# Second layer of a graph attention kernel: branch order on TensorE, one earlier start on ScalarE, another way through the last rows

### Which function is being tuned?

```python
def _L1_gnn_ref(x, adj_matrix, W, a):          # layer 0: the same with slope 0.2
    h = x @ W
    f1, f2 = h @ a[:64, 0], h @ a[64:, 0]
    e = jax.nn.leaky_relu(f1[:, None] + f2[None, :], 0.01)
    e = jnp.where(adj_matrix > 0, e, MASK_FILL)
    attention = jax.nn.softmax(e, axis=1)
    return jax.nn.elu(attention @ h)

h = jnp.maximum(_layernorm(x, axis=-1), 0.0)
x = x + _L0_gnn_ref(h, adj, L0_gnn_W, L0_gnn_a)
h = jnp.maximum(_layernorm(x, axis=-1), 0.0)
x = x + _L1_gnn_ref(h, adj, L1_gnn_W, L1_gnn_a)
```

### What was edited?

TensorE's test is turned round, so that the narrow branch stands first in its code and the wide one behind it. On ScalarE the later sets move into both branches. In set 0, ScalarE's group 6 (the seventh) waits until all parts of the values are scaled, and no longer until their low parts are finished; that wait moves to group 1 of set 1. For the last set, in the narrow branch, ScalarE copies each bank's low parts, scaled, into the row buffer (`last_rows`), where VectorE did it, and VectorE adds the high parts, and multiplies and adds each row tile by itself (`last_banks`), where stage 0 of `finish_rows` took all 8 at once.

```diff
@@ -253,6 +253,9 @@
         group_used = sem("group_used")
         row_done = sem("row_done")
         low_read = sem("low_read")
+        last_low = sem("last_low")
+        last_high = sem("last_high")
+        last_total = sem("last_total")
         opening_ready = sem("opening_ready")
         bank_read = sem("bank_read")
         mean_read = sem("mean_read")
@@ -487,7 +490,7 @@
                         cut(3 * v + 2, steep_wide[:, here, 1, 0:F], part_scratch[:, 0], 1.0)
                         cut(3 * v + 3, shallow_values[:, here, 0, 0:F], part_scratch[:, 1], 1.0 / LO)
 
-                    def group_signs(S, g):
+                    def group_signs(S, g, narrow=True):
                         if opens(S) and g < 2:
                             pass
                         elif opens(S) and g < 6:
@@ -495,9 +498,11 @@
                         else:
                             act.wait_ge(group_used, SWEEP * S + g - 3)
                         if opens(S) and g == 6:
+                            act.wait_ge(part_scaled, (2 if narrow else 3) * VALUE_PARTS)
+                            act.wait_ge(mean_summed, 2)
+                        if isinstance(S, int) and S == 1 and g == 1:
                             act.wait_ge(values_ready[0], 2 * VALUE_PARTS)
                             act.wait_ge(values_ready[1], 2 * VALUE_PARTS)
-                            act.wait_ge(mean_summed, 2)
                         act.nop(nofuse=True)
                         slab = shallow_slab(S, g).bitcast(I8)
                         for b in range(GB - 1 if by_vector(S, g) else GB):
@@ -519,7 +524,7 @@
                         act.wait_ge(thr_rows_ready, 2)
                         act.wait_ge(thr_loaded[0], 32)
                         for g in range(SWEEP):
-                            group_signs(0, g)
+                            group_signs(0, g, narrow)
                             if narrow and g in (1, 3, 5):
                                 cuts_narrow((g + 1) // 2)
                         for c in range(1, CHUNKS):
@@ -527,16 +532,33 @@
 
                     act.wait_ge(flag_ready, 2)
                     is_narrow = act.value_load(flag[0:1, 1:2])
+                    def later_supers():
+                        for S in range(1, SUPERS):
+                            for g in range(SWEEP):
+                                group_signs(S, g)
+                                if g == 6:
+                                    ends_of(S - 1)
+
+                    def last_rows():
+                        act.wait_ge(ends_ready, SUPERS - 1)
+                        for r in range(ROWS):
+                            if r < ROWS - 1:
+                                act.wait_ge(row_done, (ROWS - 1) * (SUPERS - 1) + r + 1)
+                            else:
+                                act.wait_ge(group_used, SWEEP * SUPERS)
+                            src = banks[r][:, 0:2 * PARTS * C1].rearrange("p (w t c) -> p w t c", w=2, t=PARTS)
+                            nc.scalar.activation(ends[:, r], src[:, :, 1, :], ACT.Copy, scale=1.0 / LO
+                                                 ).then_inc(last_low, 1)
+
                     with act.If(is_narrow == 1):
                         first_super(True)
+                        later_supers()
+                        last_rows()
+                        ends_of(SUPERS - 1)
                     with act.Else():
                         first_super(False)
-                    for S in range(1, SUPERS):
-                        for g in range(SWEEP):
-                            group_signs(S, g)
-                            if g == 6:
-                                ends_of(S - 1)
-                    ends_of(SUPERS - 1)
+                        later_supers()
+                        ends_of(SUPERS - 1)
                     continue
 
                 def signs(k, c):
@@ -823,10 +845,10 @@
 
                     pe.wait_ge(flag_ready, 2)
                     is_narrow = pe.value_load(flag[0:1, 1:2])
-                    with pe.If(is_narrow == 0):
+                    with pe.If(is_narrow == 1):
+                        run(True)
+                    with pe.Else():
                         run(False)
-                    with pe.Else():
-                        run(True)
                     continue
 
                 def pack_chunk(k, c, side):
@@ -1206,6 +1228,30 @@
                             to, of = ends[:, r, 1, :], banks[r][:, low:low + C1]
                         nc.vector.tensor_tensor(to, to, of, ALU.add).then_inc(bank_read, 1)
 
+                    def last_banks():
+                        S = SUPERS - 1
+
+                        def first_half(r):
+                            src = banks[r][:, 0:2 * PARTS * C1].rearrange("p (w t c) -> p w t c", w=2, t=PARTS)
+                            dve.wait_ge(last_low, r + 1)
+                            nc.vector.tensor_tensor(ends[:, r], ends[:, r], src[:, :, 0, :], ALU.add
+                                                    ).then_inc(bank_read, 1)
+
+                        def second_half(r):
+                            k = S * ROWS + r
+                            dve.wait_ge(bank_read, ROWS * S + r + 1)
+                            nc.vector.tensor_scalar(ends[:, r, 1, :], ends[:, r, 1, :], scale_c[:, k:k + 1], None,
+                                                    ALU.mult).then_inc(last_high, 1)
+                            dve.wait_ge(last_high, r + 1)
+                            nc.vector.scalar_tensor_tensor(ends[:, r, 0, :], ends[:, r, 0, :], scale_a[:, k:k + 1],
+                                                           ends[:, r, 1, :], ALU.mult, ALU.add
+                                                           ).then_inc(last_total, 1)
+
+                        for r in range(ROWS):
+                            first_half(r)
+                            second_half(r)
+                        dve.wait_ge(last_total, ROWS)
+
                     def read_banks(S, narrow):
                         read_low(S, 0, narrow)
                         for r in range(ROWS):
@@ -1214,8 +1260,8 @@
                             read_high(S, r, narrow)
                         dve.wait_ge(bank_read, ROWS * S + ROWS)
 
-                    def finish_rows(S, stage):
-                        at = [(0, 3, 7, 9, 10)[stage]]
+                    def finish_rows(S, stage, skipped=0):
+                        at = [(0, 3, 7, 9, 10)[stage] - skipped]
 
                         def then(ins):
                             at[0] += 1
@@ -1334,9 +1380,12 @@
                         else:
                             with dve.Fori(1, SUPERS) as S:
                                 one_super(S)
-                        read_banks(SUPERS - 1, narrow)
-                        for stage in range(5):
-                            finish_rows(SUPERS - 1, stage)
+                        if narrow:
+                            last_banks()
+                        else:
+                            read_banks(SUPERS - 1, narrow)
+                        for stage in range(1 if narrow else 0, 5):
+                            finish_rows(SUPERS - 1, stage, 3 if narrow else 0)
 
                     dve.wait_ge(flag_ready, 2)
                     is_narrow = dve.value_load(flag[0:1, 1:2])
```

### What did one profiled run look like?

How to read it: one execution, slowest core, us unless ns; L and a number is a source line. 1 busy time by engine, 2 the same in 40 slices (tenths; PEclk the granted TensorE clock), 3 DMA queues, 4 the chain that set the end, 5 groups by cost and what they waited for, 6 DMA issues and landing times. The chain is left out here.

```text
span 1361.9 us, 64690 instructions
## 1 busy us (share of the span) xinstructions
PE 1264.0 (93%) x25186; PEld 1242.3 (91%) x25186; DVE 1202.3 (88%) x3453; ACT 1162.9 (85%) x1288; POOL 412.6 (30%) x775
## 2 busy tenths in 40 slices
PE   8599999999999999999999868799999999898986
PEld 7599999999999999999999757799898989898986
DVE  3988988888888888888888779799999999999997
ACT  4688888888888888888887378899999999999990
POOL 2146656556555555655555000000000000000000
PEclk9699999999999999999999879899999999999999
DMA  8679999999999999999999030000000000000001
GB/s 192 188 131 199 202 192 204 207 201 191 209 200 200 203 200 203 200 200 198 203 203 191 15 126 2 9 2 18 2 18 2 18 2 18 2 18 2 18 2 26
DMA packets 114998, 157.23 MB, mean 115 GB/s; under 512 B 45952, under 2 KB 46336, under 8 KB 114880
## 3 DMA queue, kind: packets, MB, share of 16 engines
q0 software_dynamic: 74224, 136.09, 55.2%
q1 hardware_dynamic: 40080, 17.38, 5.0%
q10 hardware_dynamic: 576, 2.10, 0.4%
HBM read 285.48 MB, written 4.26 MB: 213 GB/s over the span
## 5 line engine op out<-in xcount | busy, mean ns | idle before, releaser
L550 ACT ACTIVATE sign<-thresholds,s_row 128x2048 bf16<-128x2048 f32 x256 | 512.2, 2001 | 38.6 <-PE pack L843 37.7
L384 POOL DMA_DIRECT2D adj_in<-in_adj x512 | 290.3, 570 | 152.4 <-PE pack L843 90.2
L857 PE MATMUL acc_steep<-steep_values,work 128*128 128x130 f16 x4096 | 281.9, 220 | 6.7 <-DVE work L1449 5.0
L857 PE MATMUL acc_shallow<-shallow_values,work 128*128 128x130 f16 x4096 | 281.2, 220 | 1.5 <-issue 1.5
L843 PE MATMUL pack<-powers,adj_in 128*128 128x8 bf16 x4096 | 265.2, 166 | 11.3 <-issue 8.0
L843 PE MATMUL pack<-powers,sign 128*128 128x8 bf16 x4096 | 264.6, 166 | 0.3 <-issue 0.3
L843 PEld LDWEIGHTS pack<-powers,adj_in 128*128 128x128 bf16 x4096 | 246.4, 96 | 10.8 <-issue 10.7
L857 PEld LDWEIGHTS acc_steep<-steep_values,work 128*128 128x128 fp8e4 x4096 | 241.5, 97 | 9.0 <-issue 6.1
L504 ACT ACTIVATE adj_in<-thresholds,s_row 128x1024 int8<-128x1024 f32 x234 | 245.0, 1135 | 1.9 <-PE turn L785 1.9
L857 PEld LDWEIGHTS acc_shallow<-shallow_values,work 128*128 128x128 fp8e4 x4096 | 242.0, 98 | 1.7 <-issue 1.6
L504 ACT ACTIVATE work<-thresholds,s_row 128x1024 int8<-128x1024 f32 x226 | 237.1, 1135 | 7.0 <-issue 4.1
(11 more groups left out here) (262 smaller groups left out, 2013.5 us busy)
## 6 DMA issues: line engine op xcount, KB each, us to landing
adj_in<-in_adj POOLq DMA_DIRECT2D x512, 256.0 KB, 7.4
thresholds<-threshold SPq DMA_DIRECT2D x16, 512.0 KB, 7.5
packed_adj<-in_x_turned ACTq DMA_DIRECT2D x4, 512.0 KB, 5.9
x_in<-in_x SPq DMA_DIRECT2D x64, 32.0 KB, 5.2
x_after_layer<-x_out SPq DMA_DIRECT2D x64, 32.0 KB, 4.1
sign<-x_after_layer SPq DMA_DIRECT2D x8, 256.0 KB, 2.9
out_x<-sign SPq DMA_DIRECT2D x8, 256.0 KB, 2.7
adj_in<-x_after_layer POOLq DMA_DIRECT2D x2, 512.0 KB, 7.7
```

What stands on the lines that cost most here:

```text
L384: pool.dma_start(adj_in[:, slot, :], adj[rows_of_k, c * CHUNK:(c + 1) * CHUNK]).then_inc(adj_loaded[slot], 16)
L550: nc.scalar.activation(sign[:, slot:slot + 2, :].rearrange("p a b -> p (a b)"), thresholds[:, c * CHUNK:(c + 2) * CHUNK], ACT.Sign, bias=s ...
L857: mm = pe.matmul(acc[w][:, 0:values.shape[2] * C1], work[:, w, b, :], values[:, b, :, :].rearrange("p t c -> p (t c)"), start=(b == 0), st ...
```

### What were the times without the change?

| | us |
|---|---|
| median of 3 runs (lowest, highest) | 1372.5 (1368.71, 1372.64) |
| the profiled execution, its time | 1363.61 |
| the profiled execution, its span | 1361.9 |
| busy, TensorE matmuls (PE) | 1264.0 (93%) |
| busy, VectorE (DVE) | 1202.3 (88%) |
| busy, ScalarE (ACT) | 1162.9 (85%) |
| TensorE waits for the steep matrix, 905 to 1345 us | 21.9 in 34 waits |
| ScalarE waits for TensorE, 905 to 1345 us | 4.3 in 5 waits, none before 1189 |
| VectorE waits for ScalarE's signs, 905 to 1345 us | none listed |

### What happened to the run time?

Change in run time: -0.68%.

| | before | after |
|---|---|---|
| median, us (7 runs each) | 1371.31 | 1360.35 |
| lowest to highest, us | 1366.82 to 1372.64 | 1354.88 to 1365.89 |
| ratio, 95% interval | | 0.9932 [0.9909, 0.9955] |
| profiled execution: time, span | 1363.61, 1361.9 | 1359.11, 1357.4 |

The account below looks back on a forecast made before the run. From about 905 us VectorE and TensorE were taken to set each other's pace. The opening's 8 us plus 1.5 us at the end make 9.5 us less, 1363.0; the forecast was 1363.5 us, range 1358.5 to 1369.0.

Parts of the forecast that it names:

- The far jump: Second layer's opening, TensorE: the gap after the flag is a jump to a far branch; without it the sum starts about 5 us earlier.
- From the sum to ScalarE: Second layer's opening: VectorE's 5.56 us wait nearly goes, ScalarE's 3.44 us slab wait goes too; 4 us off ScalarE's path.
- Group 6: Set 0, ScalarE: the 4.14 us idle until the last low parts are written goes, since scaling is long done by then.
- both parts: Second layer's opening: TensorE's earlier sum and ScalarE's earlier start add up to 8 us, as ScalarE's signs limit VectorE until set 1.
- The end: After the last matmul: last bank's first read to stage 1 falls from 2.95 us to 1.4, so 1.5 us less.
- The small terms: Last bank to stage 1: copy about 0.3, add 0.28, two operations about 0.2 each, 0.1 between them; 1.4 us.
- the new copy: Last bank to stage 1: ScalarE's copy of 130 columns takes about 0.3 us.
- the two short operations: Last bank to stage 1: two short operations take about 0.2 us each.
- the gaps between dependent operations: Last bank to stage 1: 0.1 us between the operations.
- should reach the end whole: From about 905 us on: what the second layer's opening saves, 8 us, arrives at the kernel's end undiminished.
- the way to a slower kernel that was named: TensorE, started earlier and fed in shorter bursts, loses its clock for two groups and more; near 1380 us; chance of slower 0.03.

### Why was the prediction right, and the step that missed?

**The main cause.** The kernel is 0.68% faster by the measured ratio (0.9932 [0.9909, 0.9955]; the medians are 1371.31 and 1360.35 us) because the opening of the second layer lost two waits that lay one behind the other on ScalarE's path, one behind TensorE's late sum over the nodes and one of 4.14 us before group 6: at the end of set 0 the work stands 8.11 us earlier, counted from the moment at which the flag is written. The new end gives 1.8 us more, and about 1.0 us is given back on the way.

**The far jump.** It was predicted that TensorE's gap between the flag and the sum over the nodes, which the trace puts down to no awaited event, is the jump over the wide branch, and that turning the order round starts the sum about 5 us earlier. It was the jump: with the order alone turned round the sum began 0.68 us after the flag instead of 6.86, and with the wide branch's code left out and the jump kept it began after 0.95. The gain was 6.2 us rather than 5. The reading left out one thing: the loads of the thresholds, 4 MB that SyncE issues just then, lengthen it. With seven of the eight held back the sum after the same far jump began 4.76 us after the flag. In all four traces with the far jump the sum begins 2.4 us after a 16 KB packet of instructions starts on its DMA queue, and that packet starts 2.37 us after the flag with the loads held back and 4.46 to 5.03 with them. The Trainium skill, in "Runtime: NRT & Kernel Launch", section "Instruction fetch mechanics", says that a taken branch whose target lies outside the pages of code held at that moment stalls until the target's page is fetched by DMA. The traces agree: with a jump over one instruction the sum began after 0.95 us, with one over 2112 matmuls after 6.86.

**From the sum to ScalarE.** It was predicted that VectorE's wait of 5.56 us would nearly go and that 4 us would come off ScalarE's path. VectorE's wait went, and with the order alone turned round ScalarE came to group 6 3.75 us earlier. Less than the 6.2 us reach it because ScalarE does not wait for the sum in the first groups: groups 0 and 1 start 6.2 and 14.6 us after the flag in both kernels and group 2 only 0.45 earlier. At group 3 ScalarE's wait for a slab shrinks from 3.44 us to 0.37, so little more was left to win there.

**Group 6.** It was predicted that ScalarE's idle 4.14 us before group 6 of set 0 vanish once it waits only for the scaling and that both parts add up to 8 us. In the kernel after group 6 follows the rounding without a gap, 8.10 us earlier, and VectorE ends set 0 8.11 us earlier. With the earlier start alone the kernel took 0.9965 [0.9944, 0.9987] of the time before. In its trace the gap is gone, and set 0 ends 3.1 us earlier; 1.1 us went to a fall of TensorE's clock in set 0, which made ScalarE wait 2.02 us at group 4 instead of 0.45.

**The end.** For the way from the last bank to the finished rows 1.5 us less were predicted; 1.7 were measured from the last bank's first read (2.95 to 1.25), 1.8 from the last matmul (3.06 to 1.29). With the new end alone the last matmul to the row stage took 1.28 us, the same. The small terms were mis-sized in both directions: the new copy took 0.28 (0.3 was said), the two short operations 0.25 and 0.29 (0.2 each), but the gaps between dependent operations were 0.03 to 0.04 us and not 0.1.

**What missed: "should reach the end whole".** The prediction held that from 905 us on nothing of the opening's gain would be lost. 0.99 of 8.11 us was. 0.82 of it went in set 2, where TensorE's granted clock was 0.83 over 10 us: for about 3 us runs of 8 matmuls took 1.07 us and not 0.63, at 1.2 GHz, after waits of some 0.7 us for VectorE. VectorE and TensorE wait for each other there, so slabs came free late: VectorE waited 1.12 us for them in that set instead of 0.42, which is 0.70 of the 0.82, and the delay stayed.

The waits do not decide the fall by themselves. In all seven traces TensorE has the same two waits of 0.74 us some 28 us into each of the sets 1 to 7, 49 places. At 7 of them the clock fell, and those 7 sets lasted 0.76 to 0.83 us longer than the same sets of the kernel before. None fell in the kernel before and in the one with the new end alone; one each in the kernel after, with the branch order alone turned round and with the wide branch left out; two each with ScalarE's earlier start alone and with the late threshold loads. It is open whether the change makes them likelier. It was no reason for a slower kernel here; the way to a slower kernel that was named, the lower clock for two groups and more, did not happen.

**Sum and range.** 9.5 us less were predicted and 8.9 measured between the profiled executions from the flag on, 9.3 by the ratio with an interval of 6.2 to 12.5. The median of 1360.35 lies within 1358.5 to 1369.0 and 3 us below the 1363.5 that were forecast; 1.2 of these come from the median before, 1371.31 and not 1372.5. That 9.5 and 8.9 lie so close is in part luck: the end gave 0.3 us more than was said and 1.0 us was lost that was put at nothing, while the two parts of the opening came to 8.1 where 8 was said.

### What carries over to other kernels?

Where an engine stands idle after a test on a register and nothing is awaited, look at which branch stands first in its code: the branch that runs belongs next to the test, above all when its first work is what others wait for, and bulk loads issued at that moment make a far jump dearer. Take a wait apart into what the buffer needs (here: that its old contents are read) and what comes later, and put each at its first real use. For an effect of a few microseconds in a kernel whose earlier part varies by more, count positions from an event just ahead of the change: the three parts here were plain in the traces, while two of the three timed ratios had intervals that held 1.

### What was not expected of the hardware?

- The place from which all second-layer positions are counted, the flag, lay at 794.2 to 803.3 us in seven traces whose first layers have the same code. The spread of 9 us is as wide as the whole gain, and it matches the 12 us between the lowest and the highest of 31 runs of the kernel before (1363.72 to 1375.72).
- After a far jump on TensorE the next matmul began 6.86, 7.35 and 7.43 us behind the write of the flag, 4.76 with most of the loads held back, and 0.95 with a jump over one instruction; the reading of the flag is 0.31 us of it in the kernel before, 0.32 in the kernel after. The matmul began 2.4 us after the start of a 16 KB packet of instructions, whatever the loads did; what the loads changed is when that packet starts.
- In sets 1 to 7 a fall of TensorE's clock of about 3 us lengthened the set by 0.8 us in 7 of 8 cases, all 7 some 28 us into a set; the eighth, 2 to 5 us into set 1 of the kernel after, cost next to nothing. The same waits of TensorE came before the clock at 42 other such places, where it did not fall.
